# A new order of work in the prologue of a gather and compressed-interaction kernel: first ids split off, base on the other queue, warming matmuls on the pair coefficients

## The edit

- The ids of group 0 (11 of 176 columns) come in a transfer of their own; the other columns follow after the selectors, with a semaphore that GpSimd waits for ahead of adding the base to them.
- The base goes out on ScalarE's queue, ahead of the pair coefficients and k1, and no longer on SyncE's.
- The warming matmuls read `pairs` (fp32) and no longer `k1_hi`; they wait for `pairs` and for k1's arrival, no longer for `k1_hi`; there are 4 of them and no longer 9.
- Six pieces of `k1_lo` come ahead of the products (before: three), one after the products 2 and 4 each, and the last two after `x1_low` and `z0_sum`.
- The transposes of x0 come after the seven pair matmuls and no longer between them; ScalarE makes `x1_hi` before it copies their result out.

```diff
--- before.py
+++ after.py
@@ -43,10 +43,11 @@
 SR = 7
 X2R = 8
 GR = 4
-WARM_UP = 9
+WARM_UP = 4
 AHEAD = 5
 GATHER_AT = (5, 8, 11, 14, 16)
 CHUNKS = M * H // COLS
+CHUNKS_FIRST, CHUNK_AT = 6, (2, 4)
 PICKED = 4
 PICK_Q = 4
 SELW = SH * P + SH * ROWS
@@ -136,6 +137,7 @@
         ps_y, ps_x1, ps_tail, ps_z = ps[0:YR], ps[YR], ps[YR + 1], ps[YR + 2]
 
         idx_in = sem("idx_in")
+        idx_late_in = sem("idx_late_in")
         idx_ready = sem("idx_ready")
         small_in = sem("small_in")
         selectors_in = sem("selectors_in")
@@ -249,9 +251,9 @@
                 sp.wait_ge(y_ready, h + 1)
                 sp.dma_start(out_v[h:h + 1, :], y_sb[:, h * HB:(h + 1) * HB]).then_inc(y_stored, 16)
 
-            sp.dma_start(ids_sb[:], ids).then_inc(idx_in, 16)
-            sp.dma_start(base_sb[:], base).then_inc(idx_in, 16)
+            sp.dma_start(ids_sb[:, 0:TG], ids[:, 0:TG]).then_inc(idx_in, 16)
             sp.dma_start(selectors, select_in).then_inc(selectors_in, 16)
+            sp.dma_start(ids_sb[:, TG:G * TG], ids[:, TG:G * TG]).then_inc(idx_late_in, 16)
             for dst, src in ((ident, ident_in), (mask, mask_in)):
                 sp.dma_start(dst[:], src).then_inc(small_in, 16)
             for t in range(PICKED, NPAIR):
@@ -400,21 +402,20 @@
                 ins.then_inc(y_full, 1)
 
             grams = 0
-            pe.wait_ge(k1h_ready, 1)
+            pe.wait_ge(pairs_ready, 1)
+            pe.wait_ge(k1_in, 16)
             for _ in range(WARM_UP):
-                pe.matmul(ps_y[YR - 1][:], k1_hi[:, 0:H], k1_hi[:, 0:COLS], start=True, stop=True)
+                pe.matmul(ps_y[YR - 1][:], pairs[:, 0:H], pairs[:, 0:COLS], start=True, stop=True)
             pe.wait_ge(selectors_in, 16)
             pick_x0(0, ps_y[0])
             pick(0, [SH * P + j * ROWS for j in range(SH)], ROWS, ps_x1).then_inc(first_picked, 1)
             for t in range(1, PICKED):
                 pick(0, [j * P + t for j in range(SH)], ROWS, ps_y[t]).then_inc(second_picked, 1)
-            pe.wait_ge(pairs_ready, 1)
             pe.wait_ge(small_in, 16 * 2)
             pe.wait_ge(first_copied, 1)
             for t in range(NPAIR):
-                if t == PICKED:
-                    x0_blocks(0, 0)
                 pair_matmul(0, t)
+            x0_blocks(0, 0)
             for g in range(G):
                 x0_groups = g + 1
                 for q in range(NQ):
@@ -540,13 +541,16 @@
                             mask[:].unsqueeze(1).to_broadcast([P, 2 * DG, KB])).then_inc(blocks_init, 1)
             dve.wait_ge(k1h_ready, 1)
             dve.wait_ge(gathered[0], 16 * TG)
-            for c in range(CHUNKS - NPAIR):
+            for c in range(CHUNKS_FIRST):
                 k1_low(c)
             for t in range(NPAIR):
                 product(0, t)
-                k1_low(CHUNKS - NPAIR + t)
+                if t in CHUNK_AT:
+                    k1_low(CHUNKS_FIRST + CHUNK_AT.index(t))
             x1_low(0)
             z0_sum(0)
+            for c in range(CHUNKS_FIRST + len(CHUNK_AT), CHUNKS):
+                k1_low(c)
             for g in range(G):
                 dve.wait_ge(x0g_ready, g + 1)
                 for q in range(NQ):
@@ -661,6 +665,7 @@
                 act.wait_ge(y_full, h + 1)
                 act.activation(y_sb[:, h * HB:(h + 1) * HB], ps_z[0:1, 0:HB], ACT.Copy).then_inc(y_ready, 1)
 
+            act.dma_start(base_sb[:], base).then_inc(idx_in, 16)
             act.dma_start(pairs[:], k0a).then_inc(pairs_in, 16)
             act.dma_start(pairs_b, k0b).then_inc(pairs_in, 16)
             act.dma_start(k1_stage, k1).then_inc(k1_in, 16)
@@ -669,8 +674,8 @@
             x0_out(0, ps_y[0])
             act.wait_ge(first_picked, 1)
             act.activation(first[:], ps_x1[0:ROWS, :], ACT.Copy).then_inc(first_copied, 1)
+            x1_high(0)
             x0g_out(0)
-            x1_high(0)
             act.wait_ge(pairs_ready, 1)
             for g in range(G):
                 act.wait_ge(x0g_ready, g + 1)
@@ -736,6 +741,7 @@
             pool.wait_ge(idx_ready, 1)
             for t in range(TG):
                 gather(0, t)
+            pool.wait_ge(idx_late_in, 16)
             add_base(TG, G * TG)
             pool.wait_ge(idx_ready, 2)
             for t in range(TG):
```

## The computation

```python
def _L0_rec_ref(x0, k0, k1, k2):
    x = x0
    outputs = []
    for k in (k0, k1, k2):
        x = jnp.einsum('bhd,bmd,ohm->bod', x, x0, k)
        outputs.append(jnp.sum(x, axis=-1))
    return jnp.concatenate(outputs, axis=1)
e = jnp.stack([tbl_0[ids[:, 0]], ..., tbl_39[ids[:, 39]]], axis=1)   # (512, 40, 16)
z = _L0_rec_ref(e, L0_rec_k0, L0_rec_k1, L0_rec_k2)                  # (512, 384)
z = z.reshape(z.shape[0], -1)
h = jnp.concatenate([z, dense_ctx], axis=1)                          # (512, 400)
h = jnp.maximum(h @ W_top1 + b_top1, 0.0)                            # (512, 512)
h = jnp.maximum(h @ W_top2 + b_top2, 0.0)                            # (512, 256)
y = h @ W_top3
return y
```

## Where the time went without the edit

| | |
|---|---|
| median of 3 runs | 689.85 us (689.38 to 690.73) |
| the profiled execution | 692.44 us, its span 690.5 us |
| TensorE matmul busy | 662.9 us, 96% of the span |
| VectorE, ScalarE, GpSimd busy | 77%, 64%, 68% |
| the chain of waits | PE 94%, DMA 2%, DVE 2%, ACT 1% |
| first matmul of layer 2 starts at | 38.53 us |

### Its profile

How to read it: one execution, slowest core, us unless ns; L and a number is a source line. 1 busy time by engine, 2 the same in 40 slices (tenths; PEclk the granted TensorE clock), 3 DMA queues, 4 the chain that set the end, 5 groups by cost and what they waited for, 6 DMA issues and landing times.

```text
span 690.5 us, 10305 instructions
## 1 busy us (share of the span) xinstructions
PE 662.9 (96%) x2645; PEld 489.1 (71%) x2645; DVE 529.8 (77%) x1376; ACT 444.3 (64%) x1537; POOL 466.5 (68%) x406
## 2 busy tenths in 40 slices
PE   0899999999999999999999999999999999999998
PEld 0566777777777767676677776777777776767776
DVE  2469898888898989898755567888889898989910
ACT  1266867777677868585743555777767786858801
POOL 5778787878787868787653465686878685535600
PEclk9999999999999999999999999999999999999999
DMA  7222236432312232222213002223131212210000
GB/s 235 49 74 64 85 82 220 122 90 49 91 44 58 58 73 67 52 75 60 81 49 90 2 17 51 74 51 90 49 91 44 69 47 63 73 34 2 0 1 0
DMA packets 54762, 45.20 MB, mean 65 GB/s; under 512 B 35129, under 2 KB 37809, under 8 KB 54449
## 3 DMA queue, kind: packets, MB, share of 16 engines
q1 hardware_dynamic: 48659, 39.75, 20.8%
q0 software_dynamic: 5632, 1.33, 2.2%
q10 hardware_dynamic: 414, 3.48, 1.5%
HBM read 9.31 MB, written 0.00 MB: 13 GB/s over the span
## 4 chain that ended last, share of the span: by engine, by line
PE 94%; DMA 2%; DVE 2%; ACT 1%; issue 0%; ACTq 0%; DVEq 0%
PE ps_y L322 22%; PE ps_y L323 22%; PE ps_y L324 21%; PE ps_x L305 13%; PE ps_tail L333 5%; PE ps_z L353 5%; DMA gram<-k 2%; PE ps_tail L346 1%; ACT k_hi L668 1%; PE ps_y L405 1%; DVE prod L517 1%; PE ps_y L467 1%; PE ps_z L391 1%; DVE k_lo L532 0%; PE ps_y L364 0%
## 5 line engine op out<-in xcount | busy, mean ns | idle before, releaser
L487 DVE SCALAR_TENSOR_TENSOR sums<-ps_y,x_g,sums 128x128 f32<-128x128 f32 x1152 | 319.9, 346 | 106.0 <-PE ps_y L324 96.8
L754 POOL TENSOR_TENSOR sums<-sums,scaled 128x512 f32<-128x512 f32 x224 | 289.7, 1293 | 141.5 <-ACT scaled L590 128.4
L590 ACT ACTIVATE scaled<-ps_y,x_g 128x128 f32<-128x128 f32 x896 | 254.0, 387 | 105.4 <-PE ps_y L324 105.4
L322 PE MATMUL ps_y<-k_hi,x_hi 128*128 128x512 f32 x640 | 315.2, 492 | 1.4 <-DVE x_lo L522 1.4
L323 PE MATMUL ps_y<-k_lo,x_hi 128*128 128x512 f32 x640 | 253.6, 396 | 0.0
L324 PE MATMUL ps_y<-k_hi,x_lo 128*128 128x512 f32 x640 | 252.1, 394 | 0.0
L723 POOL DMA_INDIRECT rows_in<-table,idx x176 | 175.9, 1000 | 43.7 <-issue 35.6
L590 ACT ACTIVATE sums<-ps_y,x_g 128x128 f32<-128x128 f32 x512 | 146.6, 372 | 78.1 <-PE ps_y L324 76.9
L322 PEld LDWEIGHTS ps_y<-k_hi,x_hi 128*128 128x128 f32 x640 | 120.2, 188 | 53.4 <-issue 20.5
L323 PEld LDWEIGHTS ps_y<-k_lo,x_hi 128*128 128x128 f32 x640 | 120.6, 188 | 48.4 <-issue 22.9
L324 PEld LDWEIGHTS ps_y<-k_hi,x_lo 128*128 128x128 f32 x640 | 120.5, 188 | 29.5
(11 more groups left out here) (69 smaller groups left out, 163.9 us busy)
## 6 DMA issues: line engine op xcount, KB each, us to landing
second<-x_t SPq DMA_DIRECT2D x108, 240.0 KB, 3.3
first<-x_t SPq DMA_DIRECT2D x45, 80.0 KB
rows_in<-table,idx POOLq DMA_INDIRECT x176, 2.4
gram<-k ACTq DMA_DIRECT2D x1, 2560.0 KB, 14.1
k_sb<-k SPq DMA_DIRECT2D x1, 2560.0 KB, 10.2
x_t<-x_t SPq DMA_DIRECT2D x28, 80.0 KB
blocks<-x_g SPq DMA_DIRECT2D x128, 10.0 KB
x_t<-rows_in SPq DMA_DIRECT2D x28, 27.5 KB
```

The source lines that it names most:

```text
L322: pe.matmul(y[:], hi, k1_hi[:, ks], start=True, stop=False)
L487: dve.scalar_tensor_tensor(out=acc, in0=y, scalar=s, in1=acc, op0=ALU.mult, op1=ALU.add).then_inc(mac_done, 1)
L590: ins = act.activation(dst[:, i * H:(i + 1) * H], ps_y[q % YR][:, i * H:(i + 1) * H], ACT.Copy, scale=x0_g[:, g % GR * DG + j, n * MB + i: ...
L754: pool.tensor_tensor(dst, dst, scaled[:, add % SR, :], ALU.add).then_inc(pool_added, 1)
```

## A guess before measuring

TensorE was taken to bound everything from layer 2's first product. Warming to 22.8, picks to 27.4, pair matmuls to 33.4, then 1.4 us put the first bank at 34.8, 3.7 us earlier: 686.1 us, range 684.9 to 687.7.

## Timing with the edit

Faster: a run takes 0.61% less time than it did.

| | before | after |
|---|---|---|
| median (5 runs each) | 689.85 us (689.38 to 691.26) | 686.02 us (685.93 to 686.53) |
| profiled execution, its span | 692.44, 690.5 us | 686.53, 684.4 us |
| first matmul of layer 2 | 38.53 us | 33.95 us |

The ratio is 0.9939, 95% interval 0.9926 to 0.9952: 3.3 to 5.1 us less, so faster. The forecast was 686.1.

What follows compares the result with a forecast made beforehand.

Steps and rivals of the forecast that it cites:

- What saved time early stays saved: From layer 2's first product on, TensorE is the limit, 94% of the chain of waits, so what the prologue saves remains.
- k1's landing: Prologue: k1 lands and warming starts about 16.3 us, against 15.9 before, its issue being one step later on its queue.
- Warming: TensorE's prologue: four fp32 matmuls, about 1.7 us each when slow, take up to 6.8 us; end taken as 22.8.
- Picking, 30 records: TensorE after warming: 30 pick records at 0.154 us take 4.6 us, to 27.4.
- seven pair matmuls: TensorE after picking: they run nearly back to back, 7 x 0.86 = 6.0 us, to 33.4.
- The copy and subtraction: Between the pair matmuls and the first bank matmul: they stay at 1.4 us, putting the first bank at 34.8.
- how early the gathers begin: Gathers of the prologue: begin perhaps 1.3 us earlier than before and land near 21.3 us, in time.
- VectorE's six pieces of the low half: VectorE's prologue: 3.9 us from 21.3, done by 25.2, so products are ready before TensorE has finished picking.
- The low half's order: VectorE alternated seven products with seven low-half pieces while TensorE waited; with six pieces first, pair matmuls run nearly back to back.
- Ids and base: Prologue loads: first gathers land in time; second gathers, needed before the fifth bank ends near 38.3 us, just fit.
- The later place of the transposes: Prologue: moving the transposes into the gap of the copy and subtraction costs nothing.
- The way to the other side: Early fp32 warming does not bring fast speed; slow picks and pair matmuls cost 10.6 us more, 691 to 696 us.

## Review

### Why the prediction was right, and where its steps were off

**The main cause.** Before, TensorE did nothing until ScalarE had made the high half of k1, 4.48 us after k1 landed, as its warming matmuls (their result is read by nobody) read it. In the changed kernel they read the pair coefficients and start when k1 lands. With that one wait put back, and everything else of the change kept, the first bank matmul of layer 2 went from 33.95 to 38.68 us, of which 0.8 us is k1 landing later in that execution and 4.5 us the wait (warming itself was 0.5 us shorter). The time went from 686.02 to 690.87 us; the kernel before took 689.85 and 690.40 us beside the two, so the gain was gone (ratio 1.0009, 0.9999 to 1.0018).

**How the 4.58 us by which the first bank came earlier are made up.** By the two chains of waits, warming started 4.71 us earlier (20.42 to 15.71) and lasted 2.26 us longer (4.21 to 6.47). The first twelve pick records took 0.93 us less (2.67 to 1.74), since TensorE was fast when they began. From there to the first bank it was 1.20 us less (11.23 to 10.03). So the new form of the warming gives back about half of the 4.71 us that the earlier start saves: with the whole old warming put back (nine matmuls on the high half), the first bank came at 36.97, only 3.02 us later, and the kernel took 689.63 us.

**What saved time early stays saved: right.** The forecast said that TensorE bounds all that follows, so an earlier first bank moves the end. From the first bank matmul to the last copy of a gram block, near the end of the kernel, it was 621.91 us in the changed kernel, and 621.92, 621.94 and 621.92 us with its old warming, with the low half's old order and without warming. The first bank came 4.58 us earlier (38.53 to 33.95), inside the 3.3 to 5.1 us that the runs give; the median moved by 3.83. The 6.1 us between the profiled spans include 1.5 us in which the profiled execution of before was granted 0.54 of the clock.

**The sum: its form right, its terms mixed, its closeness in part luck.** The forecast put the first bank at 34.8, and it was at 33.95.
- k1's landing was put at 16.3, its issue being later. TensorE started at 15.71. In the traces with the new queue order, k1's copy or the warming started between 15.60 and 16.37 us, against 15.90 before: this term is spread, and no shift shows.
- Warming was put at 6.5 us (to 22.8) and took 6.47 (to 22.18).
- Picking, 30 records, was put at 4.6 and took 4.34; seven pair matmuls were put at 6.0 and took 6.02.
- The copy and subtraction were put at 1.4 and took 1.4.

So the first bank was 0.85 us earlier than the sum had it, yet the median of 686.02 us is within 0.1 of the forecast's 686.1. The two differ because the medians moved by 0.75 us less than the first banks of the two profiled executions; what that remainder is, no run shows. The hit to a tenth is luck, the 3 to 5 us are not.

**The step that was mis-sized: how early the gathers begin.** The forecast said 1.3 us earlier, landing near 21.3. The base was added at 2.98 instead of 6.00 and the last gather of group 0 was issued at 16.54, 3.5 us earlier than before. It landed near 19, as in the run without warming (issued at 16.62, 2.38 us to landing). The forecast's sum did not feel it, since it rested on TensorE's warming until 22.2. VectorE's six pieces of the low half were forecast to start with the gathers, at 21.3; they started at 20.11, when the high half was made, and this did not show either. With the gathers there near 19, warming until 22.2 was 3 us longer than needed: with no warming at all, picks began at 19.13 and the first bank came at 32.77, 1.18 us earlier still. The time of 685.57 us can't be told from 686.02.

**The low half's order: right.** With a piece of the low half after every product, the products came 1.2 us apart and kept TensorE waiting, whose pair matmul takes 0.86. With this old order put back, it was 12.96 us from the first pick to the first bank instead of 11.77, and 687.51 us in all.

**Ids and base: undervalued.** The forecast saw them only as in time, and the gathers of group 1 as just fitting. In the changed kernel the last of these was issued at 32.68 us and TensorE picked that group at 37.71 without waiting. With ids and base loaded the old way, the first bank came 0.80 us later, and TensorE waited 0.95 us for the gathers of group 1, picking only at 39.46; the kernel took 688.38 us. Before, no such wait showed, because the first bank itself was late. So this part is worth about 1.9 us, but only beside the others.

**The parts overlap.** By first bank, taking the new warming away from the changed kernel costs 3.02 us (689.63 us); giving it to the kernel before brings 2.50 us (688.49 us). Old low-half order costs 0.96, old ids 0.80 plus the later wait. The total is 4.58. The later place of the transposes, which the forecast put at nothing, was not run alone: in the changed kernel's trace they take 0.44 us at 32.46, beside ScalarE's copy of the high part of x1, and the chain of waits does not pass through them. Nor was the kernel before run with its warming simply left out.

**The way to the other side did not come.** The fear was that fp32 warming doesn't bring the fast speed; by the forecast's own sum it would have ended at 696.7 us (686.1 and 10.6), just past the 696 it named. A warming record of 512 columns took about 0.85 us at first and a pair matmul's record 0.43 later (6.02 us for 14), and the picks behind warming were fast at once (0.87 us for six; before, 1.71). Even eleven slow pick records with no warming ahead were enough. The slow steps are twice as long as the fast ones, as the two levels of TensorE's clock (1.2 and 2.4 GHz) would have it, though the granted clock column reads 1.00 throughout the prologue; here only the steps show it. The Trainium skill, in "TensorE: Matmul & The Clock Gate", the part on the HAM clock gate, says that the array runs at 1.2 GHz after idling and that the number of slow matmuls varies between runs of one kernel. The traces agree as far as they go, one execution of each of five kernels: the same four warming matmuls took 6.47, 5.98, 5.67, 6.77 and 5.93 us, and of their eight records between four and seven ran at the full slow step.

### What to carry to other kernels

Look at what a filler or warm-up instruction reads: an operand that is made late puts its maker at the head of the critical chain. Here 4.5 us of another engine's work cost their full length as long as the filler stayed the same. When such a chain is shortened, check next what comes second (here the gathers of the next group, which TensorE would have had to wait for if their ids had not been brought forward too), and whether the filler now outlasts what it was filling. In a stage where one engine paces another, spread side work no denser than the slower one's step allows.

### What was not expected of the hardware

- **The same tiny transfer landed after 4.7 us or after 1.7 us.** The base is 0.5 KB. The view of DMA issues gives 4.7 us from issue to landing when it is second on SyncE's queue, and 1.7 us when it is first on ScalarE's. The first ids, 5.2 KB of the 82.5, took 2.2 us instead of 4.2. Before:

```profile
ids_sb<-ids SPq DMA_DIRECT2D x1, 82.5 KB, 4.2
...
base_sb<-base SPq DMA_DIRECT2D x1, 0.5 KB, 4.7
```

After:

```profile
base_sb<-base ACTq DMA_DIRECT2D x1, 0.5 KB, 1.7
ids_sb<-ids SPq DMA_DIRECT2D x1, 5.2 KB, 2.2
```

For the base the size stayed and the queue and what stood ahead of it changed; for the first ids the place stayed and the size changed. Whether the base gained by the other queue or by having no 82.5 KB ahead of it was not tested.
- **Picks alone brought TensorE's speed, and in that execution sooner than warming did.** Without warming the engine began at 19.13, and its first fast record began near 22.4, 3.3 us on. In the changed kernel it began at 15.71 and its last warming record, near 21.6, was the first fast one, 5.9 us on. In the other four executions with the same warming the first fast record began 4.2 to 6.1 us after the first slow one. With one execution of each kernel, it stays open whether the picks bring the speed sooner or only met a short case.
